# Reordering three engines' work inside one loop body: adjacency transposes ahead of the linear step, and the low half later

## The edit

The order of three engines' work in the first phase's loop body is changed; no instruction is added or removed. On TensorE, `linear(cur)` moves from behind the first hidden chunk to behind `adj_transposes(nxt)`, so that `logits`, the second hidden chunk and the transposes run ahead of it. On ScalarE, `relu(cur)` moves likewise behind `adj_copy(nxt)`. On VectorE, `low2(two)` moves behind the last two `bn_stats` and the `tensor_reduce` that writes `index`.

```diff
--- before.py
+++ after.py
@@ -590,18 +590,16 @@
                 nxt, cur, one, two, three = (group(k, c + d) for d in (1, 0, -1, -2, -3))
                 if two:
                     hidden_chunk(two, 0)
-                if nxt and not two:
+                if three:
+                    logits(three)
+                if two:
+                    hidden_chunk(two, 1)
+                if nxt:
                     adj_transposes(nxt)
                 if isinstance(k, int) and c == 0:
                     fold_transpose()
                 if cur:
                     linear(cur)
-                if three:
-                    logits(three)
-                if two:
-                    hidden_chunk(two, 1)
-                if nxt and two:
-                    adj_transposes(nxt)
                 if two:
                     hidden_chunk(two, 2)
                     hidden_chunk(two, 3)
@@ -773,16 +771,16 @@
                     normalize1(nxt, 2)
                 if two:
                     gelu(two, 0)
+                if nxt:
+                    normalize1(nxt, 3)
+                if two:
+                    gelu(two, 1)
+                if nxt and two:
+                    adj_copy(nxt)
                 if isinstance(k, int) and c == 0:
                     fold_copy()
                 if cur:
                     relu(cur)
-                if two:
-                    gelu(two, 1)
-                if nxt:
-                    normalize1(nxt, 3)
-                if nxt and two:
-                    adj_copy(nxt)
                 if two:
                     gelu(two, 2)
                     gelu(two, 3)
@@ -970,8 +968,6 @@
                     dve.tensor_tensor(place_own[:], place[:], chosen[:], ALU.mult).then_inc(place_step, 1)
                     dve.tensor_tensor(base[:], base[:], rank_ps[:, T], ALU.add)
                 x1_tile(1)
-                if two:
-                    low2(two)
                 x1_tile(2)
                 last = x1_tile(3)
                 if last:
@@ -980,6 +976,8 @@
                     dve.wait_ge(place_step, 2 * four.n + 2)
                     with nc.allow_low_precision("whole numbers below 2^24, seven of eight are zero"):
                         dve.tensor_reduce(index[:, four.n % UR], place_own[:], AX_X, ALU.add).then_inc(row_ok, 1)
+                if two:
+                    low2(two)
                 if far:
 
                     after(dve, pow1, far.n)
```

## The program it belongs to

```python
x = x + _L0_gnn_ref(_layernorm(x), adj, gnn_W, gnn_b)          # 128 graphs of 128 nodes, 128 features
x = x + _L0_ffn_ref(_layernorm(x), W1, b1, Wg, bg, Wd, bd)     # 16384 rows
...
# gnn: norm_adj = adj * deg**-0.5 (rows) * deg**-0.5 (columns); relu(norm_adj @ (nodes @ W.T + b))
# ffn: H = gelu(xf @ W1 + b1)                                  # 128 -> 512
#      probs = softmax(H @ Wg + bg); assign = argmax(probs)    # 8 experts
#      out = probs[assign] * (H @ Wd[assign] + bd[assign])
```

## Baseline

| what | value |
|---|---|
| median of 3 runs | 512.19 us (511.97 to 512.28) |
| profiled execution, its own time | 512.19 us |
| span of the profiled execution | 510.4 us |
| TensorE busy | 474.5 us (93%) |
| VectorE busy | 420.6 us (82%) |
| GpSimd busy | 365.6 us (72%) |
| ScalarE busy | 342.5 us (67%) |
| from 100 to 140 us: TensorE, VectorE, ScalarE, GpSimd busy of 40 us | 39.63, 39.00, 35.45, 34.72 us |
| granted TensorE clock from 0 to 500 us | 1.00 |

### Its profile

The page is one execution under the profiler, slowest core; times in us unless marked ns, Lnnn a source line. Parts: engine busy times, 40 slices in busy tenths (PEclk is TensorE's granted clock), DMA queues, the critical chain, the costliest instruction groups (busy, mean ns, idle before and its releaser), DMA issues.

```text
span 510.4 us, 14556 instructions
## 1 busy us (share of the span) xinstructions
PE 474.5 (93%) x3329; PEld 393.6 (77%) x3330; DVE 420.6 (82%) x1958; ACT 342.5 (67%) x724; POOL 365.6 (72%) x408
## 2 busy tenths in 40 slices
PE   1799999999999999989999999999999999999970
PEld 1677787778777777768559999999999999999960
DVE  5899999999999999997868887778777777777650
ACT  2488898889888888879775555555555555555520
POOL 3445888888888888877677777777776656656761
PEclk9999999999999999999999999999999999999995
DMA  9349234423332332210354333333333222222110
GB/s 223 99 128 262 73 110 124 116 80 102 122 108 71 122 114 74 69 41 30 90 117 99 95 98 89 97 94 92 113 108 98 75 77 78 76 76 58 42 37 0
DMA packets 68983, 48.21 MB, mean 94 GB/s; under 512 B 9011, under 2 KB 64567, under 8 KB 68928
## 3 DMA queue, kind: packets, MB, share of 16 engines
q1 hardware_dynamic: 58976, 29.73, 23.3%
q0 software_dynamic: 8448, 17.52, 10.1%
q10 hardware_dynamic: 1504, 0.35, 0.4%
HBM read 29.42 MB, written 18.66 MB: 94 GB/s over the span
## 4 chain that ended last, share of the span: by engine, by line
PE 45%; POOL 35%; issue 13%; DVE 3%; DMA 1%; ACT 0%; POOLq 0%; DVEq 0%; SPq 0%; ACTq 0%
POOL table L457 18%; POOL pow_out L436 10%; PE ps_h L634 6%; PE ps_h L635 6%; PE ps_h L636 6%; PE ps_f L648 6%; PE ps_g L648 6%; PE ps_u L648 6%; PE ps_a L648 6%; POOL rows L441 6%; PE ps_x L623 3%; DMA adj_in<-in_adj_dram 1%; POOL rows L448 1%; POOL out_dram L485 1%; DVE bn L899 0%
## 5 line engine op out<-in xcount | busy, mean ns | idle before, releaser
L485 POOL DMA_INDIRECT out_dram<-result,token x136 | 134.8, 991 | 39.4 <-issue 32.0
L457 POOL DMA_INDIRECT table<-rows,index x128 | 131.6, 1028 | 35.2 <-issue 34.7
L802 ACT ACTIVATE hidden_q<-ps_h,b_col 128x512 f32<-128x512 f32 x136 | 93.1, 686 | 87.5 <-PE ps_h L636 87.5
L759 ACT ACTIVATE hidden<-ps_h,b_col 128x512 f32<-128x512 f32 x128 | 84.8, 689 | 3.5 <-PE ps_h L558 3.5
L634 PE MATMUL ps_h<-yhat_hi,w_hi 128*128 128x512 f32 x136 | 64.6, 475 | 0.3 <-ACT hidden_q L802 0.3
L556 PE MATMUL ps_h<-x2hat_hi,w_hi 128*128 128x512 f32 x128 | 59.5, 465 | 1.6 <-issue 0.8
L436 POOL TENSOR_TENSOR pow_out<-pow_in,minus_half 128x8 f32<-128x8 f32 x32 | 53.3, 1665 | 9.9 <-DVE pow_in L1009 9.9
L635 PE MATMUL ps_h<-yhat_lo,w_hi 128*128 128x512 f32 x136 | 53.6, 394 | 0.0
L636 PE MATMUL ps_h<-yhat_hi,w_lo 128*128 128x512 f32 x136 | 53.6, 394 | 0.0
L441 POOL TENSOR_TENSOR rows<-pow_in,minus_half 128x4 f32<-128x4 f32 x32 | 33.3, 1042 | 26.6 <-DVE pow_in L1009 26.6
L558 PE MATMUL ps_h<-x2hat_hi,w_lo 128*128 128x512 f32 x128 | 50.6, 395 | 0.0
(11 more groups left out here) (143 smaller groups left out, 1171.5 us busy)
## 6 DMA issues: line engine op xcount, KB each, us to landing
rows_b<-table SPq DMA_DIRECT2D x136, 69.5 KB
x_in<-in_x_dram SPq DMA_DIRECT2D x32, 256.0 KB, 3.2
adj_in<-in_adj_dram SPq DMA_DIRECT2D x32, 256.0 KB, 3.6
out_dram<-result,token POOLq DMA_INDIRECT x136, 2.3
wd_sb<-in_L_ffn_Wd_dram SPq DMA_DIRECT2D x4, 512.0 KB, 8.2
table<-rows,index POOLq DMA_INDIRECT x128, 2.7
table<-filler SPq DMA_DIRECT2D x9, 69.5 KB
bd_all<-in_L_ffn_bd_dram SPq DMA_DIRECT2D x1, 512.0 KB, 6.9
```

The source lines that it names most:

```text
L457: pool.indirect_dma_start(table, bass.IndirectOffsetOnAxis(ap=index[:, n % UR, t:t + 1], axis=0), rows[:, n % UR, t], None).then_inc(scatt ...
L485: pool.indirect_dma_start(out_rows, bass.IndirectOffsetOnAxis(ap=token[:, q.slot, t:t + 1], axis=0), result[:, q.slot, t], None, bounds_ch ...
L759: act.activation(hidden[:, c], ps_h[c % 2][:], ACT.Gelu, bias=b1_col[:, c:c + 1]).then_inc(h_sb, 1)
L802: act.activation(hidden_q[:, q.slot2, c], ps_h[c % 2][:], ACT.Gelu, bias=b1_col[:, c:c + 1]).then_inc(bh_sb, 1)
```

## Timing with the edit

The kernel now needs 1.3% more time.

The changed kernel takes 519.14 us (median of six runs, 517.24 to 519.95), the kernel before 512.24 us (511.91 to 512.36). The ratio is 1.0129, with a 95% interval of 1.0108 to 1.0150: slower. The profiled execution took 519.57 us, with a span of 517.8 us; its counterpart took 512.19 us.

A forecast was written before the change was run, and what follows sets the result against it. The prediction took VectorE's own 7.24 us a body as the bound, overtaken by a new 7.5 us loop between engines: about 0.27 us in some 29 bodies, or 8 us on 512 us, gives 520 us, range 514 to 526 us.

The forecast's parts named there:

- the sign: Whole kernel: slower, 520 us against 512 us; chances slower 0.83, within 0.2% 0.09, faster 0.08.
- the main part: First phase's loop body: late `low2` and `linear` close a 7.5 us loop between engines, against 7.24 us, about 8 us.
- 2.7 + 3.35 + 1.14 us: First-phase body: addition to `low2`'s end, then first chunk to `linear`'s end, then `relu`; with 0.3 us handovers, 7.5 us.
- 0.27 us a body in 29 bodies: First phase: the 7.5 us loop exceeds the 7.24 us body by about 0.27 us, some 29 times, or 8 us.
- VectorE's own sum: Middle of the first phase: VectorE's instructions follow without a gap and set the body of 7.24 us.
- the other effects don't count: Outside the loop: later `low2` gives ScalarE's high-half copy more time, second phase untouched; counted as nothing.
- way to no change: First-phase loop: shorter handovers or faster TensorE steps keep it under 7.24 us, time stays 512 us; chance within 0.2% 0.09.
- 8 us were forecast from the loop: First phase: about 0.27 us for each of some 29 bodies, the whole slowdown expected.

## Afterwards

### Why the prediction was right, and where its parts were off

**The size and the sign.** 520 us were forecast and 519.14 us measured (ratio 1.0129, 1.0108 to 1.0150), against 512.24 us before. The sign and the mechanism of the main part were right; that the size came out within 1 us was in part luck, since one term was too large and another was missing.

**The main cause: a loop between engines, closed by two moves together.** The prediction said that VectorE's `low2`, put behind the statistics, would delay the first hidden chunk; that `linear` would come only behind logits, second chunk and transposes; and that `relu` and the next addition on VectorE would wait for it, a loop of 2.7 + 3.35 + 1.14 us and 0.3 us of handovers, 7.5 us. The changed kernel's trace has 2.77 + 3.44 + 1.14 + 0.30 us, 7.65 us, and its bodies are 7.65 us apart on average, with VectorE idle for 0.4 us for `agg` in 16 of 18 of them. With `low2` put back alone the bodies were at 7.43 us on average, as good as before (7.42), and the kernel took 513.94 us. With `linear` moved one chunk further, and no work added, they took 8.34 us and the kernel 537.08 us. So the loop and not an engine's load sets the steady part of the changed kernel; it accounts for about 4 us of the 7.4 us between the two profiled executions. The late `low2` is not free by itself, which the prediction didn't say: moved alone, in the kernel before, it gave bodies of 7.56 us (2.5 us more over the same 18 bodies) and 515.61 us, through another loop that goes over the logits and the expert choice.

**The step that failed: 0.27 us a body in 29 bodies, over a body of 7.24 us.** The prediction took the one body that it had read as all bodies, and said that VectorE's own sum set it. The loop came out 0.15 us longer than forecast, but the bodies of the kernel before averaged 7.42 us and not 7.24, since every third from 126 us on took about 8 us: in the one that starts at 126.49 us, GpSimd had four scatters instead of three ahead of the reciprocal roots of the second layer norm, and VectorE waited 0.67 us for these roots. In the changed kernel this wait doesn't appear; GpSimd waits for VectorE's input to them instead (8.7 us in 13 waits between 60 and 200 us, 2.5 us in 4 before). The chain that ended last in the kernel before went through GpSimd for 35% of the span, and the prediction passed over it. The excess was 0.22 us a body in 18 bodies, 4.0 us in all. In the last six bodies, of which some carry VectorE's work on the list of tiles in both kernels, the difference was 0.1 us.

**The second step that failed: "the other effects don't count".** The prediction put everything outside the loop at nothing, and the start cost part of what the steady part had not. ScalarE normalizes its second tile ahead of `relu` in the first two bodies too. TensorE then finished its work early, idled for 3.54 us, and its granted clock read 0.50 from 28 to 32 us, where the kernel before kept 1.00; a matmul of 512 columns took 0.63 us instead of 0.39. The third addition came 2.9 us late. With the old order put back in these two bodies alone the clock stayed at 1.00 in the profiled execution and the kernel took 517.32 us (ratio 1.0090, against 1.0129: 2.0 us). The Trainium skill, "TensorE: Matmul & The Clock Gate", section "What's actually happening", states that the array's clock is at 1.2 GHz when idle and 2.4 GHz when busy and takes no level between; this trace agrees from 24 us on, with 0.50 and 1.00 and, between them, 0.81 and 0.83 only in the two stretches in which the length of the matmuls changes.

How much the start costs is not fixed. The new order of the first two bodies alone, in the kernel before, cost 0.2% (513.71 against 512.85 us); with `low2` put back, the clock fell earlier, `linear` was back at full clock and the third addition came 0.85 us late. And of six runs of the changed kernel the three with a mean granted clock of 0.985 took 517.24 to 518.71 us, the three with 0.980 took 519.57 to 519.95 us.

The two errors cancelled for the most part: 8 us were forecast from the loop; in the profiled executions 4.0 us came from it in the 18 steady bodies, 0.6 us from the five bodies ahead of them and 2.9 us from the start (2.0 us by the medians of the runs).

**Not slower after all?** The prediction's way to no change was that shorter handovers or a faster TensorE would keep the loop under VectorE's 7.24 us. The handovers measured 0.23, 0.03 and 0.04 us, the 0.3 us that had been assumed, and TensorE's part took 3.44 us, 0.09 us more than forecast, so it didn't happen.

**How it could have been seen.** The Trainium skill, "Perfetto Trace Analysis", section "Optimization Strategy", advises to look for the gaps on the engine one optimizes for and for the semaphore that ends each. In the changed kernel that leads to the cause: VectorE's one regular gap of 0.42 us ends with `agg`. In the kernel before, the same view shows gaps of 0.55 to 0.67 us ended by GpSimd, three times between 60 and 210 us, and that was the number that the prediction lacked.

**What stays open.** The second loop, through the logits and the expert choice, was shown with `low2` late alone (515.61 us, bodies of 7.56 us); that it is slack in the changed kernel follows from its logits standing ahead of `linear`, and from VectorE waiting for `agg` alone there. An attempt to open both loops with `low2` left late, by moving `linear` and `relu` forward, only made new waits: of TensorE for ScalarE (0.34 and 0.40 us a body) and of VectorE for the ranks (0.4 us), 520.60 us in all. So it wasn't shown that a late `low2` can be had for nothing, nor that it can't. What sets the 7.40 us of the bodies with `low2` put back isn't settled either: TensorE was busy for 99.85 of the 100 us from 100 us on, and the chain of waits went through GpSimd. Why the clock fell at one point of the start in one kernel and later in another with the same order there stays open too.

### What to carry to other kernels

In a pipeline over several engines, add up each loop of waits (work on one engine, handover, work on the next, back to the first instruction of the next round) and compare it with the mean round, over enough rounds to see those that are longer: a move can be free only as long as each loop through the moved instruction stays below it, and two moves can close a loop together that neither closes alone. Read what an order does to the first rounds apart from the steady ones; an engine that gets ahead there only waits longer, and here TensorE came out of such a wait of 3.54 us at half its clock.

### What the runs showed of the hardware

- After TensorE's idle time of 3.54 us, which ended at 25.27 us, its granted clock fell to 0.50, and it was back before 36 us: the readings 0.81, 0.50, 0.83 of three stretches of 4 us put the low part at some 7 us, as an estimate (1.5 + 4 + 1.4 us). With the order that avoids it the kernel was 2.0 us of 519 faster. With the same order there and `low2` put back, TensorE's idle time was 4.60 us, ended at 24.86 us, and the readings were 0.76, 0.50 and 0.88 from 20 to 32 us, again some 7 us by the same estimate. In the kernel before, TensorE's idle times between 24 and 28 us were 0.98 and 0.62 us, and the clock stayed at 1.00.
- The granted clock of a stretch is to be read together with durations: it reads 1.00 from the start of both traces, but the eight matmuls of `mix` take 2.05 us at 11.7 us and 1.06 us at 32.2 us in the kernel before, so TensorE ran at about half its rate there.
- Runs spread with the mean granted clock: the six runs of the changed kernel lay between 517.24 and 519.95 us, the longest three at 0.980 and the others at 0.985; four with the old start lay between 516.87 and 517.70 us, the longest at 0.981 and the others at 0.987 to 0.990. That the new start widens the spread isn't shown, since 19 runs of the kernel before lay between 511.97 and 514.08 us.
- Handovers by semaphore: from VectorE's end to TensorE's start 0.23 us, from TensorE to ScalarE 0.03 us and from ScalarE to VectorE 0.04 us, in the changed kernel's body from 186.73 us. They make 0.30 us of a 7.65 us loop.
- GpSimd leaves 0.30 us between two scatters of 0.96 us, so a fourth scatter in a body costs it 1.26 us, and of that 0.67 us came through to VectorE in the body from 126.49 us of the kernel before.
